# A four-stage transformer kernel on one core: token-major down product, attention order and statistics tile by tile, weight splits and query tables on GpSimd

**Profile.** One profiled execution on the slowest core, in us unless ns is written; L12 is line 12 of the kernel. 1 busy time (PEld: TensorE's weight loads), 2 busy tenths in 40 slices (PEclk: granted clock), 3 DMA queues, 4 the chain that ended last, 5 costly groups with the idle time before them and its releaser, 6 DMA issues.

```text
span 1792.5 us, 27245 instructions
## 1 busy us (share of the span) xinstructions
PE 1579.3 (88%) x8266; PEld 1196.4 (67%) x8266; DVE 1105.8 (62%) x2949; ACT 901.1 (50%) x1931; POOL 57.6 (3%) x61
## 2 busy tenths in 40 slices
PE   3339999779997999999598998988998898999998
PEld 3236555555554888788376776767777676887887
DVE  7967666267654444444777877868787776333333
ACT  5422666426665233333276776776776674333332
POOL 3320000100000000000200000000000000000000
PEclk9566999869999999999799999999999999999999
DMA  6440000000000200000100000000000004000000
GB/s 214 155 191 1 1 1 1 2 1 1 1 1 25 117 1 1 0 0 0 27 1 1 1 2 1 0 1 1 1 0 1 1 1 188 1 12 12 0 12 12
DMA packets 19965, 44.35 MB, mean 25 GB/s; under 512 B 7552, under 2 KB 17408, under 8 KB 18304
## 3 DMA queue, kind: packets, MB, share of 16 engines
q1 hardware_dynamic: 19840, 42.96, 6.4%
HBM read 27.23 MB, written 15.73 MB: 24 GB/s over the span
## 4 chain that ended last, share of the span: by engine, by line
PE 71%; DVE 14%; issue 7%; ACT 6%; DVEq 1%; POOL 0%; ACTq 0%; POOLq 0%
PE ps L1209 12%; PE ps L1211 12%; PE ps L1210 12%; PE ps L1456 5%; PE ps L1156 5%; PE ps L1272 5%; PE ps L1288 4%; PE ps L1301 4%; PE ps L1484 4%; ACT prb L675 2%; PE ps L1447 2%; DVE nmax L876 2%; PE ps L1445 2%; PE ps L1446 1%; PE ps L1250 1%
## 5 line engine op out<-in xcount | busy, mean ns | idle before, releaser
L876 DVE TENSOR_REDUCE nmax<-ps 128x1 f32<-128x512 f32 (+3 forms) x304 | 192.7, 660 | 102.5 <-PE ps L1275 69.7
L946 DVE TENSOR_TENSOR prod<-gel,ps 128x512 f32<-128x512 f32 x128 | 88.0, 688 | 217.3 <-PE ps L1211 215.8
L570 ACT ACTIVATE prob<-ps 128x1024 f32<-128x1024 f32 (+1 forms) x192 | 152.1, 812 | 97.9 <-PE ps L1291 69.8
L498 ACT ACTIVATE inh<-prod 128x512 fp32r<-128x512 f32 x128 | 80.9, 632 | 214.9 <-DVE prod L946 214.9
L1272 PE MATMUL ps<-kTa,qTa 128*128 128x512 f32 (+3 forms) x384 | 161.5, 468 | 9.4 <-DVE nmax L876 6.1
L675 ACT ACTIVATE prb<-prb,nmb 128x192 f32<-128x192 f32 x256 | 113.4, 444 | 111.3 <-DVE nmb L1104 111.2
L601 ACT ACTIVATE gel<-ps 128x512 f32<-128x512 f32 x128 | 76.4, 597 | 152.7 <-PE ps L1211 152.6
L949 DVE TENSOR_TENSOR inl<-prod,inh 128x512 fp32r<-128x512 f32 x128 | 89.2, 697 | 89.4 <-ACT inh L498 89.4
L1288 PE MATMUL ps<-qTa,kTa 128*128 128x512 f32 (+3 forms) x384 | 129.2, 411 | 4.6 <-ACT prob L570 4.6
L1456 PE MATMUL ps<-wTb,oT 128*128 128x256 f32 x528 | 119.5, 379 | 0.7 <-ACT oT L498 0.7
L1288 PEld LDWEIGHTS ps<-qTa,kTa 128*128 128x128 f32 x384 | 71.4, 197 | 60.3 <-ACT prob L570 41.3
(11 more groups left out here) (216 smaller groups left out, 3501.8 us busy)
## 6 DMA issues: line engine op xcount, KB each, us to landing
wb_keep<-wTs SPq DMA_DIRECT2D x1, 5120.0 KB, 18.7
wTb<-wb_keep SPq DMA_DIRECT2D x1, 5120.0 KB, 17.7
wqr<-L_attn_b_wq SPq DMA_DIRECT2D x1, 2048.0 KB, 11.6
wor<-L_attn_b_wo SPq DMA_DIRECT2D x1, 2048.0 KB, 14.5
X<-L_attn_a_x SPq DMA_DIRECT2D x1, 2048.0 KB, 10.3
wd_keep<-wdl SPq DMA_DIRECT2D x1, 2048.0 KB, 6.3
wd_keep<-wdh SPq DMA_DIRECT2D x1, 2048.0 KB, 10.8
wlow_keep<-wgl SPq DMA_DIRECT2D x1, 2048.0 KB, 15.2
```

Of the source, the lines that this page charges most:

```text
L570: act.activation(prob[:, step % 2, 2 * v:2 * v + 2, 0:w], ps[:, 3 + 2 * v:5 + 2 * v, 0:w], ACT.Exp)\
L876: dve.tensor_reduce(nmax[:, i, half, h0:h0 + nh], ps[:, 1 + n % 2, 0:nh * w].rearrange("p (h k) -> p h k", h=nh), AX.X, ALU.max, negate=Tr ...
```

**Starting point.**

- time, median of 3 (lowest, highest): 1796.5 us (1790.36, 1796.54)
- the profiled execution, its span: 1794.32 us, 1792.5 us
- mean granted TensorE clock: 0.934
- PE, DVE, ACT, POOL busy: 88%, 62%, 50%, 3%
- last down product of the first FFN starts: 858.31 us
- first scores of attention B start: 899.46 us
- attention B's last output half starts: 1504.03 us
- last `yT` copy of the second FFN starts: 1785.94 us
- 1100 to 1400 us (attention B): PE 271.2, DVE 230.4, ACT 205.8 us busy
- 1500 to 1792 us (mostly FFN): PE 282.3, DVE 110.2, ACT 91.3 us busy

**Reference program.**

```python
x = L0_attn_a_x                                  # (2, 1024, 256) float32
x = x + attn_a(layernorm(x))                     # 16 heads of 16, one key/value head, causal
x = x + ffn(layernorm(x))                        # 256 -> 2048 (gate, up) -> 256
x = x + attn_b(layernorm(x))
x = x + ffn(layernorm(x))                        # the same weights again

def ffn(x):                                      # weights from 4-bit codes and scales
    gate, up = x @ Wg.T, x @ Wu.T
    return (gelu_tanh(gate) * up) @ Wd.T

def attn_b(x):                                   # 16 query heads, 4 key/value heads of 128
    q, k, v = x @ wq.T, x @ wk.T, x @ wv.T
    q, k = rope(rmsnorm(q) * q_norm_w), rope(rmsnorm(k) * k_norm_w)
    scores = q @ k.T / sqrt(128)                 # key j is seen if 0 <= i - j < 128
    return (softmax(scores) @ v) @ wo.T
```

**Change tried.** The down product takes the activations as the stationary operand and the weights as the moving one, so that its output is token-major; the copy to `yT`, the transposes back and their waits are gone, and VectorE adds the output from PSUM to `X`. In attention B the first half of the output product moves ahead of the key transposes and ScalarE's probability scaling ahead of its copies of those transposes. The statistics are taken one tile at a time in every tile, and their reciprocal square root rides with that of the query norm. The projection weights are split by GpSimd alone during the last chunk of the first FFN, into the places of the gate and up low parts as these fall free, and GpSimd builds the query rope tables earlier in that FFN; VectorE builds the key tables after it.

```diff
+WP_ORDER = (1, 0, 5, 2, 3, 4)
...
         wgh = sb("wgh", [P, 2, MLP], F32R)
-        s = ExitStack()
-        wqTh = sb("wqTh", [P, 2, HB * DB], F32R, s)
-        s.close()
         wgl = sb("wgl", [P, 2, MLP], F32R)
         s = ExitStack()
         wqr = sb("wqr", [P, HB, E], F32, s)
         wor = sb("wor", [P, 2, HB, P], F32, s)
         s.close()
-        s = ExitStack()
-        sb("up_high", [P, 2, MLP], F32R, s)
-        wkvTh = sb("wkvTh", [P, 2, 2 * KVB * DB], F32R, s)
-        xT1h = sb("xT1h", [P, 2, 2, P], F32R, s)
-        xT1l = sb("xT1l", [P, 2, 2, P], F32R, s)
-        s.close()
         wuh = sb("wuh", [P, 2, MLP], F32R)
         wul = sb("wul", [P, 2, MLP], F32R)
+        wqTh = wgl
+        wkvTh = wul[:, :, 0:2 * KVB * DB]
+        xT1h, xT1l = (wul[:, n, 2 * KVB * DB:2 * KVB * DB + 2 * E].rearrange("p (a r k) -> p a r k", a=2, r=2)
+                      for n in range(2))
...
-            sp.wait_ge(sem("x_updated"), FROM + 16 + 2 * CHUNKS)
-            for n in range(2):
-                sp.dma_start(tabs[:, n, :, 0:64], cos.rearrange("(t p) d -> p t d", p=P)).then_inc(sem("tab_in"), 16)
-                sp.dma_start(tabs[:, n, :, 64:128], sin.rearrange("(t p) d -> p t d", p=P)).then_inc(sem("tab_in"), 16)
-            sp.dma_start(PT[:, 0, 0, :], qw.rearrange("(a n) -> a n", a=1).broadcast_to([P, DB])).then_inc(sem("tab_in"), 16)
-            sp.dma_start(PT[:, 0, 1, :], kw.rearrange("(a n) -> a n", a=1).broadcast_to([P, DB])).then_inc(sem("tab_in"), 16)
+            qkw = X[:, TILES, :]
+            for n, w in enumerate((qw, kw)):
+                sp.dma_start(qkw[:, n * DB:(n + 1) * DB], w.rearrange("(a n) -> a n", a=1).broadcast_to([P, DB]))\
+                  .then_inc(sem("qtab_in"), 16)
+            sp.dma_start(qtab[:, 1, :, 0:64], cos.rearrange("(t p) d -> p t d", p=P)).then_inc(sem("qtab_in"), 16)
+            sp.dma_start(qtab[:, 1, :, 64:128], sin.rearrange("(t p) d -> p t d", p=P)).then_inc(sem("qtab_in"), 16)
+            sp.wait_ge(sem("down_mm"), CHUNKS * NT)
+            sp.dma_start(ktab[:, 0, :, 0:64], cos.rearrange("(t p) d -> p t d", p=P)).then_inc(sem("ktab_in"), 16)
+            sp.dma_start(ktab[:, 0, :, 64:128], sin.rearrange("(t p) d -> p t d", p=P)).then_inc(sem("ktab_in"), 16)
...
+            w1, w2 = X[:, TILES, 0:64], X[:, TILES, 64:128]
+            b1, b2 = (w.rearrange("p (a d) -> p a d", a=1).broadcast_to([P, TB, 64]) for w in (w1, w2))
+            co, si = qtab[:, 1, :, 0:64], qtab[:, 1, :, 64:128]
+            pool.wait_ge(sem("qtab_in"), 64)
+            pool.tensor_tensor(qtab[:, 0, :, 0:64], co, b1, ALU.mult)
+            pool.tensor_tensor(qtab[:, 0, :, 64:128], co, b2, ALU.mult).then_inc(sem("qtab"), 1)
+            pool.wait_ge(sem("qtab"), 1)
+            pool.memset(qtab[:, 1, 0, 0:64], 0.0).then_inc(sem("qtab"), 1)
+            pool.wait_ge(sem("qtab"), 2)
+            pool.tensor_tensor(w2, qtab[:, 1, 0, 0:64], w2, ALU.subtract).then_inc(sem("qtab"), 1)
+            pool.wait_ge(sem("qtab"), 3)
+            pool.tensor_tensor(qtab[:, 1, :, 0:64], si, b2, ALU.mult).then_inc(sem("qtab"), 1)
+            pool.wait_ge(sem("qtab"), 4)
+            pool.tensor_tensor(qtab[:, 1, :, 64:128], si, b1, ALU.mult).then_inc(sem("qtab"), 1)
+
             pool.wait_ge(sem("wb_back"), 16)
             pool.wait_ge(sem("wlow_kept"), 32)
-            pool.wait_ge(sem("gate_mm"), CHUNKS * NT)
-            pool.wait_ge(sem("up_mm"), CHUNKS * NT)
-            for n in range(6):
-                pool.tensor_copy(proj_weights(wqTh, wkvTh, n), proj_weights(wqT, wkvT, n)).then_inc(sem("wp_hi"), 1)
-
+            done = (CHUNKS - 1) * NT
+            for k, n in enumerate(WP_ORDER):
+                if n in (0, 5):
+                    pool.wait_ge(sem("up_mm"), done + 2 * KVB * DB // P)
+                else:
+                    pool.wait_ge(sem("gate_mm"), done + 4 * n)
+                hi = proj_weights(wqTh, wkvTh, n)
+                pool.tensor_copy(hi, proj_weights(wqT, wkvT, n)).then_inc(sem("wp_hi"), 1)
+                pool.wait_ge(sem("wp_hi"), k + 1)
+                pool.tensor_tensor(proj_weights(wqTl, wkvTl, n), proj_weights(wqT, wkvT, n), hi.bitcast(F32),
+                                   ALU.subtract).then_inc(sem("wp_lo"), 1)
...
-                        if st == NT + 2:
-                            output(f, i, 0)
                         act.wait_ge(sem("gate_mm"), g + st + 1)
                         if st >= 2:
                             act.wait_ge(sem("prod"), FROM + g + st - 1)
@@ -605,14 +624,6 @@
                         copy(inh[:, st % 3, :], prod[:, st % 2, :], "in_hi")
                         if t == FFN_SPLIT:
                             split_chunk(2 * i + (n0 + k + 1), 1 - k)
-                    output(f, i, 1)
-
-            def output(f, i, k):
-
-                c = (i + f * 2) * 2 + k
-                act.wait_ge(sem("down_mm"), (c + 1) * NT)
-                act.wait_ge(sem("y_tp"), FROM + c * 2)
-                copy(yT[:, :, :], ps[:, 6:8, :], "y_ready")
...
                     projected(m, 5, 0, nx)
+                    shares(3)
                     transposed(m, 0, nx)
-                    shares(3)
                     transposed(m, 1, nx)
...
                     def residual(k):
 
+                        dve.wait_ge(sem("down_mm"), ((i + f * 2) * 2 + (k + 1)) * NT)
                         for m in range(2):
-                            dve.wait_ge(sem("y_tp"), FROM + ((i + f * 2) * 2 + k) * 2 + m + 1)
                             xt = X[:, bass.ds(i * 2 * CT + (k * CT + 2 * m), 2), :]
-                            dve.tensor_tensor(xt, xt, TP[m].rearrange("p (t e) -> p t e", t=2), ALU.add).then_inc(sem("x_updated"), 1)
+                            dve.tensor_tensor(xt, xt, ps[:, 6 + m, :].rearrange("p (t e) -> p t e", t=2), ALU.add)\
+                               .then_inc(sem("x_updated"), 1)
 
                     for st in range(2 * NT):
                         k, t = divmod(st, NT)
+                        if st == NT + 2:
+                            residual(0)
                         dve.wait_ge(sem("gelu"), FROM + g + st + 1)
                         dve.wait_ge(sem("up_mm"), g + st + 1)
                         dve.tensor_tensor(prod[:, st % 2, :], gel[:, st % 2, :], ps[:, 4 + st % 2, :], ALU.mult)\
@@ -948,8 +962,6 @@
                         dve.wait_ge(sem("in_hi"), g + st + 1)
                         dve.tensor_tensor(inl[:, st % 3, :], prod[:, st % 2, :], inh[:, st % 3, :].bitcast(F32), ALU.subtract)\
                            .then_inc(sem("in_lo"), 1)
-                        if st == NT + 3:
-                            residual(0)
...
+            PER_C = CT * (PER_M + 1 + 2) + 1
+
+            def tile_moments(x, slot):
+
+                dve.memset(ryy[:, :], 0.0)
+                ch.link(dve.bn_stats(stats[:, slot, :], X[:, x, :]))
+                dve.memset(rtmp[:, :], 0.0)
+                ch.link(dve.bn_aggr(mv[:, slot, :], stats[:, slot, :]))
...
+            def norm_q(m, par, chunk=None):
 
                 dve.wait_ge(sem("ss"), m * 5 + 5)
+                n = HB
+                if chunk is not None:
+                    n = HB + CT
+                    dve.tensor_scalar(mean[:, bass.ds(chunk * CT, CT)], mv[:, :, 0], 1.0, None, ALU.mult)
+                    dve.tensor_scalar(ssb[:, HB:n], mv[:, :, 1], LN_EPS, None, ALU.add)
                 ch.link(dve.tensor_scalar(ssb[:, 0:HB], ssb[:, 0:HB], RMS_EPS * DB, None, ALU.add))
-                rsqrt(rq[:, :], ssb[:, 0:HB], rqt[:, :])
+                rsqrt(rq[:, 0:n], ssb[:, 0:n], rqt[:, 0:n])
+                if chunk is not None:
+                    dve.tensor_scalar(rstd[:, bass.ds(chunk * CT, CT)], rq[:, HB:n], 1.0, None, ALU.mult)
                 for b in range(2):
                     for h in range(2):
-                        last = dve.tensor_scalar(rqs[HALF * h:HALF * (h + 1), par, b, :], rq[HALF * b:HALF * (b + 1), h::2],
+                        last = dve.tensor_scalar(rqs[HALF * h:HALF * (h + 1), par, b, :], rq[HALF * b:HALF * (b + 1), h:HB:2],
                                                  -1.0, None, ALU.mult)
...
-            def weight_low(n):
-                dve.wait_ge(sem("wp_hi"), n + 1)
-                dve.tensor_tensor(proj_weights(wqTl, wkvTl, n), proj_weights(wqT, wkvT, n),
-                                  proj_weights(wqTh, wkvTh, n).bitcast(F32), ALU.subtract).then_inc(sem("wp_lo"), 1)
-
             def tokens_low(m, par):
                 dve.wait_ge(sem("xT1"), m + 1)
                 dve.tensor_tensor(xT1l[:, par, :, :], TP[0][:, 0:E].rearrange("p (r k) -> p r k", r=2),
 
             ch.at(base)
             token_tile(0, 0, 0)
-            weight_low(0)
             tokens_low(0, 0)
             token_tile(1, 1, 1)
-            for n in (1, 2, 3, 4):
-                weight_low(n)
-
-            dve.wait_ge(sem("tab_in"), 96)
```

(131 more changed lines are left out.)

**Effect.** New time over old: 0.9668, so faster.

The changed kernel takes 1733.2 us (median of 4, 1732.67 to 1743.12) against 1796.5 us before; the ratio is 0.9668, 95% interval [0.9628, 0.9709]. Run a second time beside other kernels it took 1734.95 us, ratio 0.9661 [0.9645, 0.9677].

A forecast was written before the change was run, and what follows sets the result against it. TensorE was taken to pace both FFNs, VectorE the stretch between FFN and attention; in attention B TensorE waits for copies. Savings of 13 + 13 + 17 + 8 = 51 us, 50 kept, gave 1746 us, range 1728 to 1770.

The forecast's parts named there:

- down product: Both FFNs: twelve 256-column products cost the same as six of 512; dropping the way back to token order saves about 13 us.
- the stretch between the first FFN and attention B: Between first FFN and second attention: VectorE is the chain; weight splits and half the table work leave it, saving 12 to 15 us.
- the new order in attention B: Attention loop: an output half fills TensorE's 1.5 us wait per tile for ScalarE's PT copy; at most 24 us, 17 counted.
- the statistics: Attention loop: spreading the four-tile statistics, with their long square-root chain, by tiles saves net 8 us.
- four removed stalls of 4.5 us, less 16 tiles at 0.6 us: Attention loop: waits for VectorE's PT go; spread statistics put 0.9 us into every tile, with 0.3 us to spare.
- ScalarE's later copies: Attention loop: copies now behind the probability scaling should give some of the at most 24 us back, leaving 17 us.
- The output half: Attention loop: an output half of 1.7 us on TensorE runs where it waited 1.5 us a tile for ScalarE.
- The way back to token order: Both FFNs: eight transposes after each of eight chunks, 1.1 us, and 1.2 us at four loop ends, about 13 us saved.
- the product itself should cost the same: FFN down step: twelve 256-column products, started each 0.11 to 0.12 us as in attention's output projection, match six in 1.39 us.
- this stretching: Last chunk of first FFN: GpSimd working beside VectorE stretches VectorE's operations, a smaller loss, since they have slack there.
- the 20 us of work: Between first FFN and second attention: about 20 us of VectorE work from 862 us; first scores stood at 899.5 us before.
- The way to slower: FFN down steps: 0.19 us weight loads cannot overlap, 2.3 us a step, about 1860 us in all; slower given 0.03.

**Why the prediction was right, and where its terms were not.**

The forecast was 1746 us, with a range of 1728 to 1770; 1733.2 us were measured. Its sum was 51 us, in four terms: down product 13, the stretch between the first FFN and attention B 13, the new order in attention B 17, the statistics 8. The measured stages give 59 us, and the terms differ more than the sum. Three terms were too large, by some 7, 3 and 3 us, and the statistics were too small by 17. Another 4 us come from order and statistics together, each of which is worth that much more while the other is not yet made. That the time came within 13 us of the forecast is in part luck: the errors have opposite signs.

**The main cause.** Of 61.5 us between the two profiled executions 43.1 lie in attention B, and they come from the two changes made there. One is the order: TensorE's first output half ahead of the key transposes, and ScalarE's probability scaling ahead of its copies of them. The other is the layernorm statistics, taken tile by tile and no longer four tiles at once in one tile of each loop body. With both put back this stage took 606.1 us, against 606.5 us before and 563.4 us in the changed kernel, and the whole kernel 1778.65 us. The statistics are the larger part. With the four-tile statistics put back alone the kernel took 1760.98 us, 27.8 us more (24.9 in the stage), with the order alone 1752.16 us, 19.0 us more (13.9 in the stage).

**Statistics: forecast 8 us, measured 24.9.** This is the term of the sum that failed, on both sides: the forecast was four removed stalls of 4.5 us, less 16 tiles at 0.6 us. It charged 0.6 us to each of 16 tiles for the spread statistics, as if VectorE's path there always set TensorE's pace. With the order put back, the two tiles of a loop body that never had the four-tile chain of operations take 34.9 and 34.9 us with the spread statistics and 35.0 and 34.8 us without; with the new order they take 34.0 and 33.4 against 33.4 and 33.4, so one of two loses 0.6 us. And it took the removed stall for 4.5 us a body, where putting the chain back lengthens its tile by 5.6 to 6.6 us in the four bodies (from 33.8 to 39.4 us in the third), and by 6.1 to 6.7 us with the order back too (from 35.2 to 41.4). The stall itself is 4.67 us before the change and 4.8 us in all four bodies of the run with the chain alone put back. Its cost above that goes with the clock there: the two bodies whose tile had a granted clock of 0.96 pay 5.6 us, those with 0.91 and 0.92 pay 6.2 and 6.6. Behind the stall TensorE goes on at half clock. TensorE in the kernel before, behind the stall and in another tile:

```profile
1255.74 1.19 PE L1445 MATMUL ps<-PT,vb 128*128 128x256 f32 x2 [4.67 <-DVE PT L1031]
...
1258.87 2.34 PE L1484 MATMUL ps<-kTb,qTb 128*128 128x192 f32 x8
```

```profile
1283.48 0.59 PE L1445 MATMUL ps<-PT,vb 128*128 128x256 f32 x2
...
1285.07 0.50 PE L1156 MATMUL ps<-ident,xn 128*128 128x128 f32 x2
```

The same group of value products takes 3.13 us behind the stall and 1.59 us elsewhere, and the granted clock says why. The kernel before again: the end of the stall, the 5 us behind it, and the whole tile. Columns: stretch, its length, busy time of PE, PEld, DVE, ACT, POOL with counts, granted clock, DMA share, GB/s.

```profile
1250.00:1255.00 5.00, 1.07 (x5) 0.59 (x4) 4.02 (x23) 2.02 (x9) 0.00 (x0) 0.86 0.01 2
1255.00:1260.00 5.00, 4.26 (x12) 2.81 (x13) 3.75 (x16) 3.15 (x8) 0.00 (x0) 0.50 0.00 0
...
1221.26:1262.54 41.28, 34.73 (x174) 27.58 (x174) 31.86 (x122) 25.25 (x75) 0.00 (x0) 0.92 0.00 0
```

The same tile of the same loop body after the change:

```profile
1183.65:1217.43 33.78, 33.29 (x184) 26.85 (x182) 28.31 (x104) 25.16 (x75) 0.00 (x0) 1.00 0.00 0
```

0.50 is the level of 1.2 GHz and 1.00 that of 2.4. The whole tile had 0.92 before and has 1.00 after the change. The Trainium skill, TensorE: Matmul & The Clock Gate, section What's actually happening, says that half rate is the default state and that activity releases it; by that rule a wait can cost more than its length, and for this one the trace agrees (5.6 to 6.6 us for 4.8 of waiting).

**Order: forecast 17 us, measured 13.9 (17.7 with the old statistics).** The mechanism was right: 25 us of waiting for ScalarE's copy vanish. What was to give some back was named wrongly. The forecast gave that part to ScalarE's later copies, which now stand behind the probability scaling. But TensorE's wait for ScalarE's copy of the query and key transposes (qTb) is 4.8 us before and after, and with the scaling put back behind the first copy the kernel took 1741.23 us and is slower by 2.5 us in the tiles. It was VectorE's copy of the transposed probabilities, for which TensorE waits 19.2 us once it gets there sooner, in place of the 10.0 us with the order put back, above all at the loop ends, where the order gains nothing. The output half, too, was taken as 1.7 us and lasts 3.45: its eight float32 products run as sixteen pieces 0.22 us apart, and eight had been counted. So it covers the 1.5 us of ScalarE's copy with room to spare.

**Down product: forecast 13 us for both FFNs, measured 6.1.** The way back to token order, a copy and eight transposes a chunk, went nearly as counted: read by the distances of ScalarE's GELUs, the step from one loop body to the next takes 7.1 us in place of 9.2 and the chunk changes inside a body 4.2 in place of 5.1. But "the product itself should cost the same" was 0.03 us a step off: 4.21 us in place of 4.18. A 256-column product starts each 0.1195 us in this series and not each 0.114 to 0.115 as in the output projection of attention A, so twelve take 1.43 us where the six of 512 columns took 1.39. Over some 124 steps 0.03 us are 3.7 us. And in the first FFN's last chunk GpSimd's subtractions for the projection weights stalled VectorE, for 1.95 us of the kernel's time: with these subtractions back on VectorE behind the FFN, that FFN took 272.06 us in place of 274.01. The forecast had named this stretching and called it covered by slack. Four operations that take 7.1 us in place of 1.4, and one ahead of them with 2.64 us in place of 0.69, were more than the slack: from GELU to GELU one step took 9.5 us in place of 4.2, and the steps behind it made up for a part only.

**Between FFN and attention B: forecast 13 us, measured 9.7.** VectorE is the chain there for the most part, as said, but the 20 us of work counted for it were too few: it is busy 25.9 us in the stretch. Two statistics, 1.5 us, stand newly at the end of the chain, which the sum had not counted. And it waits: the projections start earlier, but for 5.7 us at the low clock, 0.43 us from product to product, and VectorE waits 2.0 us for their squares and 1.1 us for a copy of the tokens. With the weight subtractions back on it, 7 us of work, the stretch grew by 3.95 us only.

**The way to slower** (weight loads of 0.19 us that can't overlap, 2.3 us a down step) did not come: twelve products with their loads of 0.19 us take 1.43 us.

**What to carry to other kernels.**

A wait of a few microseconds that only one tile in four has can be the dearest item of a loop: here it was paid in full, and again in the clock behind it. The changed kernel still has one such wait, 3.6 to 3.9 us at each loop end at a granted clock of 0.96. Compare the tiles of one loop body before you look at averages, and spread such work where each tile has room. Work that is moved up gives part of the gain to the next releaser, so read who releases it next; and when a series is to run on a form that another stage already shows, multiply the difference of a few nanoseconds by the count before you call it equal.

**What the hardware showed unexpectedly.**

VectorE's single normalising operation, 0.41 us as a rule, took up to 2.56 us beside GpSimd's two-operand subtractions of 2.40 us, and in the run where GpSimd only made copies there the one beside a copy took 1.13 us. It waited for the other engine's instruction to end: in the changed kernel the four operations ended at 820.11, 822.59, 823.64 and 826.09 us, each 0.15 us behind the end of a GpSimd instruction (819.96, 822.44, 823.49, 825.94). The Trainium skill, SBUF — State Buffer, section SBUF: two separate sides, describes an exclusive lock on a port pair that the two engines share, held for the whole instruction; the trace agrees. VectorE was idle for half of that FFN (133 us busy of 274), and 7.7 us of stretching in one place were still enough to hold up TensorE.

TensorE's 256-column float32r products start 0.1195 us apart in the down step and 0.114 to 0.115 us apart in the output projection of attention A, both at a granted clock of 1.00 and with weight loads of 0.19 us. What makes the difference of 4% was not tried.
